# Counting, clearing and centring of the first phase with one SBUF operand each

**Trace summary.** The page is one execution under the profiler, slowest core; times in us unless marked ns, Lnnn a source line. Parts: engine busy times, 40 slices in busy tenths (PEclk is TensorE's granted clock), DMA queues, the critical chain, the costliest instruction groups (busy, mean ns, idle before and its releaser), DMA issues.

```text
span 3263.8 us, 50020 instructions
## 1 busy us (share of the span) xinstructions
PE 2283.3 (70%) x12152; PEld 1856.9 (57%) x12152; DVE 1656.8 (51%) x6519; ACT 810.5 (25%) x2165; POOL 2495.1 (76%) x2066
## 2 busy tenths in 40 slices
PE   6777766777776666565564876776777677664998
PEld 5655555555554555555553876766767677661333
DVE  6676666666666444444442433333333333323998
ACT  3454444444442000000000000000000000002999
POOL 7777777777777888888888877778877878786443
PEclk8677777687776555555555877777777777776999
DMA  7777776776775555555554545545454554544897
GB/s 211 205 217 210 205 205 203 207 216 205 204 204 170 89 90 87 88 88 88 89 90 82 132 102 105 109 107 111 97 106 99 108 109 100 107 75 116 292 296 254
DMA packets 410483, 479.41 MB, mean 147 GB/s; under 512 B 164354, under 2 KB 253058, under 8 KB 410434
## 3 DMA queue, kind: packets, MB, share of 16 engines
q1 hardware_dynamic: 216946, 311.68, 32.8%
q0 software_dynamic: 150144, 64.19, 19.5%
q10 hardware_dynamic: 43344, 103.04, 8.3%
HBM read 298.26 MB, written 180.40 MB: 147 GB/s over the span
## 4 chain that ended last, share of the span: by engine, by line
POOL 55%; issue 20%; PE 9%; DMA 8%; DVE 5%; ACT 1%; SPq 0%; DVEq 0%; ACTq 0%; POOLq 0%
POOL early L438 19%; POOL ax L445 18%; POOL axe L445 11%; POOL hd L454 7%; DMA axe<-sums,addi_a 4%; DMA ax<-sums,addi_b 3%; PE pD L1039 1%; PE pQ L962 1%; DVE late L883 1%; PE pQ L1059 1%; PE pX L1061 1%; PE pX L1062 1%; PE pQ L1061 1%; PE pX L1059 1%; PE pQ L1062 1%
## 5 line engine op out<-in xcount | busy, mean ns | idle before, releaser
L438 POOL DMA_INDIRECT early<-in_x,gidx x782 | 759.3, 971 | 238.7 <-issue 237.1
L445 POOL DMA_INDIRECT ax<-sums,addi_b x391 | 616.4, 1577 | 132.9 <-issue 115.5
L445 POOL DMA_INDIRECT axe<-sums,addi_a x391 | 610.4, 1561 | 119.7 <-issue 107.3
L1039 PE MATMUL pD<-vals,early 128*128 128x64 f32 x1960 | 331.9, 344 | 311.6 <-ACT sums L591 311.2
L591 ACT ACTIVATE sums<-pD 128x256 f32<-128x256 f32 x196 | 75.1, 383 | 1862.1 <-DMA ax<-sums,addi_b 1116.4
L1039 PEld LDWEIGHTS pD<-vals,early 128*128 128x128 f32 x1960 | 318.4, 256 | 331.6 <-issue 331.6
L1017 PE MATMUL pB<-ident,middle 128*64 128x128 f32 x3136 | 463.3, 319 | 30.3 <-DMA middle<-axe 30.3
L454 POOL DMA_INDIRECT hd<-hsc,sput x391 | 381.9, 977 | 120.0 <-issue 114.9
L1017 PEld LDWEIGHTS pB<-ident,middle 128*64 128x64 f32 x3136 | 439.9, 166 | 39.4 <-issue 30.5
L852 DVE SCALAR_TENSOR_TENSOR early<-srow,scolf,pQ 128x128 f32<-128x128 int32 (+3 forms) x392 | 197.8, 541 | 506.1 <-PE pD L1039 506.1
L1039 PE MATMUL pD<-vals,late 128*128 128x64 f32 x784 | 190.2, 424 | 276.9 <-ACT sums L591 275.1
(11 more groups left out here) (119 smaller groups left out, 3285.8 us busy)
## 6 DMA issues: line engine op xcount, KB each, us to landing
srow<-in_src_row SPq DMA_DIRECT2D x294, 256.0 KB, 4.0
middle<-axe SPq DMA_DIRECT2D x392, 128.0 KB
axe<-zero ACTq DMA_DIRECT2D x96, 512.0 KB
late<-in_xt SPq DMA_DIRECT2D x98, 256.0 KB, 5.9
hd<-late SPq DMA_DIRECT2D x98, 256.0 KB, 2.1
ax<-zero ACTq DMA_DIRECT2D x98, 256.0 KB
keep<-nf_row SPq DMA_DIRECT2D x196, 128.0 KB, 3.2
late<-hd SPq DMA_DIRECT2D x98, 256.0 KB, 3.1
```

The costliest lines, as they stand in the source:

```text
L438: nc.gpsimd.indirect_dma_start(rows[:, r, g % G, half_row:half_row + D], None, x, at(gidx[:, b * 2 * G + g:b * 2 * G + g + 1])).then_inc(p ...
L445: nc.gpsimd.indirect_dma_start(table_, at(addi[ph][:, col:col + 1]), sums[:, b % 2, g, :], None, compute_op=ALU.add).then_inc(into, 16)
L1039: ins = nc.tensor.matmul(half(pD, q)[:, i * D:(i + 1) * D], lhs, vals[:, q, j * D:(j + 1) * D], start=(j == i), stop=(j == js[-1]))
```

**Old kernel.**

- median of 3 runs: 3264.91 us (3264.84 to 3266.68)
- the profiled execution, its time / its span: 3265.53 us / 3263.8 us
- busy over the span: PE, DVE, ACT, POOL: 70%, 51%, 25%, 76%
- gathers of the first phase, L438: 782, mean 971 ns, 238.7 us idle before them
- 600 to 1000 us, busy us of PE, DVE, ACT, POOL: 285.79, 276.10, 191.34, 304.03
- 1100 to 1200 us, the same: 61.58, 42.67, 4.98, 83.54

**Task.**

```python
def L0(x, src, dst, W_edge, b_edge, W_res, b_res):
    msg = relu(concatenate([x[dst], x[src] - x[dst]], -1) @ W_edge + b_edge)
    agg = segment_max(msg, dst, num_segments=x.shape[0])
    agg = where(isfinite(agg), agg, 0.0)
    return agg + x @ W_res + b_res

def L1(x, alpha, vals, rows, cols):          # rows = src, cols = dst
    ax = segment_sum(vals[:, None] * x[cols], rows)
    ax = alph * segment_sum(vals[:, None] * ax[cols], rows)
    return clip(nan_to_num(ax - x), -10.0, 10.0)

x = layernorm(x + L0(...))                   # 100000 nodes x 64, 50000 edges
x = layernorm(x + L1(...))
```

**Patch.**

`amount` (the count) becomes a tensor_scalar with one operand and an added zero, with its sum as before. The guard reads its second operand from PSUM instead of the copy; the cleared values are written back to PSUM, from where the sum and the centring read them. The third temporary goes. TensorE's next transposes into `pM` wait for the centring instead of the clearing.

```diff
-        tmp = carve(P, 3, G * D)
+        tmp = carve(P, 2, G * D)
...
-                t0, t1, t2 = (groups(tmp[:, i, :]) for i in range(3))
+                t0, t1 = (groups(tmp[:, i, :]) for i in range(2))
+                most, t2 = product[:, :, 0:D], product[:, :, D:2 * D]
...
-                    ins = v.scalar_tensor_tensor(out=rel[:, q, g, :], in0=rel[:, q, g, :], scalar=2.0, in1=rel[:, q, g, :],
-                                                 op0=ALU.min, op1=ALU.min, accum_out=count[:, q, g:g + 1])
+                    ins = v.tensor_scalar(rel[:, q, g, :], rel[:, q, g, :], 2.0, 0.0, ALU.min, ALU.add, accum_out=count[:, q, g:g + 1])
...
-                v.scalar_tensor_tensor(out=t1, in0=t0, scalar=FMAX, in1=t0,
+                v.scalar_tensor_tensor(out=t1, in0=t0, scalar=FMAX, in1=most,
                                        op0=ALU.is_le, op1=ALU.mult).then_inc(p1_guard, 1)
...
-                v.scalar_tensor_tensor(out=t2, in0=t1, scalar=0.0, in1=product[:, :, D:2 * D],
+                v.scalar_tensor_tensor(out=t2, in0=t1, scalar=0.0, in1=t2,
                                        op0=ALU.max, op1=ALU.add).then_inc(p1_used, 1)
...
-                hold(p1_used, done(b - 1))
+                hold(p1_cent, done(b - 1))
...
-            hold(p1_used, NB)
+            hold(p1_cent, NB)
```

**Forecast.** The prediction took GpSimd's gathers to bound the first phase, with VectorE time to spare. Its one gain was 0.03 us a batch less gather delay, 3 us, with nothing added by waits or PSUM operands: 3262 us, range 3251 to 3269.

**Effect.**

| | before | after |
|---|---|---|
| median of 7 runs | 3264.84 us (3262.68 to 3268.64) | 3254.34 us (3250.06 to 3261.33) |
| span of the profiled execution | 3263.8 us | 3252.1 us |
| gathers of the first phase: number, busy, mean | 782, 759.3 us, 971 ns | 782, 749.2 us, 958 ns |
| idle before them | 238.7 us | 238.6 us |
| start of the last gather | 1001.2 us | 991.0 us |

What follows compares the result with a forecast made beforehand.

Steps and rivals of the forecast that it cites:

- a change within 0.2%: Whole kernel: time stays within 0.2% of before, chance 0.54; faster by over 0.2% had 0.31, slower 0.15.
- a shift of the product that makes the stored rows (L711) away from the gathers' starts: First phase: moving L711 off the gather's start could give up to 15 us.
- GpSimd's gathers bound the first phase; VectorE's own time does not count.: First phase: gathers and their issue, 533.9 + 167.9 us, fill a 700 us stretch; VectorE time saved becomes idle time.
- What pays is that VectorE holds the gathers back.: First phase: what VectorE does to the gathers may pay; all disturbance over 782 gathers is 29 ns each, 23 us.
- How the delay is divided: Gathers' 23 us: L711 0.15 us a batch, 15 us; changed operations at most 0.08 us (8 us), taken as 0.03 us, 3 us.
- The share of the stored rows' product (L711) "stays".: First phase: L711, two SBUF operands and untouched by the change, keeps its 15 us in 98 batches.
- The wait of TensorE's transposes for the centring costs nothing, nor do operands in PSUM.: First phase: the transposes wait already for the scan, so nothing is added; PSUM operands cost VectorE no more, 410 ns against 0.41 us.
- The other side: First phase: a faster one-operand count holds back one gather a batch by 0.15 us, costing 15 us, to 3280 us.

**Why the prediction was right, and where a step was not.**

The measured 3254.34 us lies in the range of 3251 to 3269 us, but 7.7 us below the 3262 us given as the likeliest, and the gain, 10.5 us, was sized too small by more than three times, at 3 us. The likeliest outcome had been a change within 0.2%, with a chance of 0.54; it came out 0.31% faster. That the range reached so low was partly luck: its lower end was argued from a shift of the product that makes the stored rows (L711) away from the gathers' starts, and that product moved onto more of them.

A gather's delay, below, is what it took over the shortest, 0.94 us, put down to the VectorE instruction that was running as it began; all 782 gathers of the first phase are sorted so.

- **GpSimd's gathers bound the first phase; VectorE's own time does not count.** Right. The change left the count at 374 ns (378 before), the idle time between the gathers at 238.6 us (238.7), and took 10.1 us from the gathers' busy time (759.3 to 749.2 us) and 10.5 us from the kernel (3264.84 to 3254.34 us).
- **What pays is that VectorE holds the gathers back.** Right, and this is the main cause of the gain: a gather that begins while VectorE runs an instruction with two SBUF operands is held back until that instruction ends, but for 0.11 to 0.14 us. Gathers that began in a count lost 10.4 us in all before the change and 0.3 us after it. With the count alone changed the kernel took 3255.41 us against 3264.33 us; with all but the count changed it took 3262.08 us. With the change, and the second operand of the stored rows' product taken from PSUM too (which leaves out the normalization), it took 3244.1 us.
- **How the delay is divided: of 23 us in all, "15 us in 98 batches" to L711, the product that makes the stored rows, "at most 0.08 us (the other 8 us)" a batch to the changed operations, and of these 3 us as the gain.** This is the step that failed. The total of 23 us was right (22.8 us by the timelines), its division was not: it was read off one batch, at 605 us, in which the long gather happened to begin in L711. Over all batches only 17 gathers began there and lost 3.1 us; 162 began in a count and lost 10.4 us, and 11 in the centring and lost 1.3 us; 76 began in the step comparison (L695), which the prediction left out, and lost 5.5 us. So the changed operations held 11.9 us with the guard's 0.2 us, not 3 us and not even 8 us. The batch was misread as well. The gather of 607.91 us does not begin beside the centring, which starts 0.07 us after it; it begins 0.24 us into a count, and the one before it 0.27 us into another. So two gathers did meet a count there, but late:

```profile
606.39 0.38 DVE L742 SCALAR_TENSOR_TENSOR early<-early 128x224 f32<-128x224 f32 x1
606.66 0.95 POOL L438 DMA_INDIRECT early<-in_x,gidx  x1 [0.30 <-issue]
...
607.67 0.37 DVE L742 SCALAR_TENSOR_TENSOR early<-early 128x224 f32<-128x224 f32 x1
607.91 0.95 POOL L438 DMA_INDIRECT early<-in_x,gidx  x1 [0.30 <-issue]
```

Of the 162, the 29 that began within the first 0.10 us of a count lost 5.4 us, the other 133 lost 5.0 us. Four batches further on, the gather at 648.45 us, begun 0.07 us into a count, took 1.12 us; two timelines from different places would have shown it.
- **The share of the stored rows' product (L711) "stays".** Not quite. It rose from 3.1 to 7.3 us, as 38 gathers began in it instead of 17, while the share of the step comparison ahead of it (L695) fell from 5.5 to 2.2 us. The sum of the two went from 8.6 to 9.5 us and all the rest from 2.3 to 2.8 us, and that is why 11.5 us of relief in the changed operations (11.9 to 0.4) became 10.1 us of gather time.
- **The wait of TensorE's transposes for the centring costs nothing, nor do operands in PSUM.** Right, to within what VectorE and TensorE can spare: TensorE stood idle before those transposes for 0.8 us in the 700 us from 300 to 1000 us (0.3 before), and clearing, sum and centring take 420, 415 and 412 ns against 410, 408 and 414 ns. All of that is on an engine with slack.
- **The other side: a faster count with one operand that holds GpSimd back and costs 15 us.** It did not come. The count with its accumulated sum takes 374 ns, as good as the old one, and holds next to nothing (0.3 us over 154 meetings). The Trainium skill says so in SBUF — State Buffer, "Who interferes with whom": `tensor_scalar` can enter the two-port modes, but not in the form that also writes out its accumulator. The trace agrees, by those 374 ns.

What stays open is how the meetings are set: which VectorE instruction a gather meets depends on how the two loops lie to each other, and no run here fixed that.

**What to carry to other kernels.**

Where GpSimd's indirect DMAs set the pace, look through VectorE's instructions for those with two SBUF operands, even when VectorE has time to spare: give one operand from PSUM, or use a form with one operand. The gain is read from the gathers' durations over their shortest, sorted by the instruction that runs when each begins, over the whole phase and never over one batch. What is left afterwards is the next target: here the gathers lost another 7.5 us of busy time and the kernel 10.2 us (3254.34 to 3244.1 us) when the stored rows' product took an operand from PSUM.

**What the hardware showed that was not expected.**

Only the beginning of a gather is exposed to an instruction with two SBUF operands. A count begun 0.07 to 0.08 us ahead of a gather, and so ending 0.30 us into it, stretched it from 0.94 to 1.12 and 1.13 us; the stored rows' product (L711), begun 0.13 us ahead and ending 0.27 us into it, to 1.09 us. These gathers ended 0.82 us after the instruction, and so, within 0.02 us, did the other gathers of the kernel before that took 0.99 us or more and began in an instruction with two SBUF operands. But the instruction has to be there first: in the kernel before, the guard, with two operands from SBUF, began 0.03 to 0.10 us after the start of 35 gathers, and none of them took over 0.95 us. Counts that lay in the middle of a gather changed neither: they took 0.37 to 0.39 us there too. That the part held is the reading of the gather's indices from SBUF is a guess; no run shows it.

An operation with one tensor from SBUF can hold a gather back too. The step comparison L695 (512 elements in 0.42 to 0.48 us, while L717, the product of the node rows, takes 0.68 us for 512) still cost 2.2 us over 54 meetings in the run in which the stored rows' product took an operand from PSUM. The timeline there:

```profile
464.17 0.48 DVE L695 TENSOR_SCALAR early<-srow,key 112x512 f16<-112x512 int32 x1
464.31 1.15 POOL L438 DMA_INDIRECT early<-in_x,gidx  x1 [0.30 <-issue]
```

It is a plain `tensor_scalar` from SBUF to SBUF with a column of scalars beside its tensor, faster for its size than its neighbour L717, and it holds the gather as two operands do: 0.34 us of it were left, and the gather lost 0.21 us. No experiment took it away, so this is read from the trace only. It is also held itself: after the change, ahead of the gather of 609.15 us, it took 0.66 us across the end of the gather before, where the count and L711 before the change never took more than 0.43 us in 490 instructions:

```profile
608.44 0.66 DVE L695 TENSOR_SCALAR early<-srow,key 112x512 f16<-112x512 int32 x1
```

The Trainium skill, in SBUF — State Buffer, "Who interferes with whom", has both directions: a VectorE operation in a two-port mode contends with GpSimd, and whoever is first holds the other for the whole instruction. The trace agrees for L695 in kind, but not for a gather that is first, in the length: a gather of 0.94 us lengthened L695 by about 0.2 us and a count of 0.38 us inside it not at all, so it does not hold VectorE for all its time. Here the measurement decides.
